# A four-stage convolution kernel: the remainder rows of the convolution stage first and in four banks, and a new order in the snake stage

### What does this kernel compute?

```python
x = x + _L0_conv_ref(_gn(x), codebooks)   # 8 residual codebooks of 512 entries
x = x + _L1_conv_ref(_gn(x), ...)         # "convolution stage" here
x = x + _L2_conv_ref(_gn(x), ...)         # four directional scans, relu(conv1d) row by row
x = x + _L3_conv_ref(_gn(x), ...)         # "snake stage" here
```

```python
q, k, v = jnp.split(hidden, 3, axis=1)
out = irfft2(rfft2(to_patches(q)) * rfft2(to_patches(k)))
out = (out - mu) / jnp.sqrt(var + 1e-05) * ln_w + ln_b
return einsum('bchw,oc->bohw', v * out, w_proj) + b_proj
```

### Which lines change?

In the convolution stage each band now has one bank (0, 1, 6, 7), its two halves in two slots of it. The remainder rows are multiplied first: `rest(n, 0)` writes one slot of each bank, and `rest(n, 1)`, which waits for the first, the other. `conv` then adds the 128-row tiles. Bank 4 (`TURN_BANK`) is for `turn`, bank 5 (`PATCH_BANK`) for `inverse`. TensorE's order is rest(n+1, 0), dft(n), rest(n+1, 1), half of conv(n+1), turn(n-2), the other half, inverse(n), project. VectorE's normalisation and `turn` run one block later than before.

In the snake stage the upper half of the next-but-one image's `offset_conv` moves to the odd pass (sets 7 to 9), the lower half to sets 3 to 5 of the even pass; the steps of the two group norms move between the items accordingly; running sums 3 and 4 go ahead of `join`, and the odd pass's `join` from set 7 to set 4; and the first set of a pass starts on two banks after the first of ScalarE's two copies.

```diff
+CONV_BANKS = (0, 1, 6, 7)
+SLOT = 256
 OUT_BANK = 2
+TURN_BANK, PATCH_BANK = 4, 5
 PIX = PATCH * PATCH
...
+            def rest(n, swap):
+                j, g = divmod(n, G)
+                if swap:
+                    pe.wait_ge(s_rest, START + n + 1)
+                else:
                     pe.wait_ge(s_xi[g], START + loads(g, j))
...
+                    if n == 0:
                         pe.wait_ge(s_direct["act"], START + 4)
                         pe.wait_ge(s_direct["dve"], START + 5)
...
+                for pair in range(2):
+                    if n and not swap:
+                        pe.wait_ge(s_qkv, START + PAIRS * (n - 1) + 2 * pair + 2)
+                    for u in range(2):
+                        py = 2 * pair + (u ^ swap)
+                        rows = slice(PIX * u, PIX * u + REST)
+                        mm = pe.matmul(slot(py, u), xr[rows, g, P * py:P * (py + 1)], wc[rows, 2, :],
+                                       start=(swap == 0), stop=False, skip_group_check=True)
+                if not swap:
+                    mm.then_inc(s_rest, 1)
...
+            def conv(n, pys):
+                g = n % G
+                for py in pys:
+                    for m in range(2):
                         for u in range(2):
                             at = P * (2 * py + u)
...
+                            mm = pe.matmul(slot(py, u), xi[:, m, g, at:at + P], wc[:, m, :],
+                                           start=False, stop=(m == 1), skip_group_check=True)
                     mm.then_inc(s_conv, 1)
...
+            def dft(n):
+                g = n % G
+                pe.wait_ge(s_qkv, START + PAIRS * (n + 1))
+                if n:
+                    pe.wait_ge(s_prod, START + 2 * n)
+                if g == 2 and n > G:
+                    pe.wait_ge(s_biased, START + 2 * (n // G))
+                if n > 2:
+                    pe.wait_ge(s_yt, START + n - 2)
                 for m, at in ((fa, 0), (fb, QC)):
...
+                    if at and n:
+                        pe.wait_ge(s_ln, START + LN_STEPS * (n - 1) + 3)
                     for h in range(2):
                         rows = slice(PIX * h, PIX * (h + 1))
                         pe.matmul(ps[0:PRODS, 2 + 2 * h + (at > 0), :], m[rows, :],
                                   qkv[rows, g, :, at:at + QC], start=True, stop=True).then_inc(s_dft, 1)
...
+            rest(0, 0)
+            rest(0, 1)
+            conv(0, range(PAIRS))
+            for n in range(BLOCKS):
+                if n + 1 < BLOCKS:
+                    rest(n + 1, 0)
+                dft(n)
+                if n + 1 < BLOCKS:
+                    rest(n + 1, 1)
+                    conv(n + 1, (0, 1))
+                if n == LATE:
+                    inverse(n)
+                if n > 1:
+                    turn(n - 2)
+                if n + 1 < BLOCKS:
+                    conv(n + 1, (2, 3))
+                if n != LATE:
+                    inverse(n)
+                if n % G == 1 and n > G:
+                    project(n // G - 1)
+            turn(BLOCKS - 2)
+            turn(BLOCKS - 1)
             project(J - 1)
...
+                if g == 2 and j:
+                    add_bias(j - 1)
+                if n < BLOCKS - 1:
+                    copy_qf(n)
+                    if n:
+                        deviation(n - 1)
+                else:
+                    deviation(n - 1)
+                if (g, j) in DEVIATIONS:
+                    next_deviation(DEVIATIONS[g, j])
+                if n == BLOCKS - 1:
+                    copy_qf(n)
+                if n + 1 < BLOCKS:
+                    copy_qkv(n + 1, (0, 1))
+                if n > 1:
+                    copy_yt(n - 2)
+                if n + 1 < BLOCKS:
+                    copy_qkv(n + 1, (2, 3))
+                if j + 1 < J:
+                    if g == 0:
+                        for i in range(G):
+                            act.wait_ge(s_xi[i], START + loads(i, j))
+                        act.wait_ge(s_xn, START + j + 1)
+                    for k in range(3 * g, min(3 * g + 3, ACT_TAPS)):
+                        lay_tap(nc.scalar.copy, k, j + 1).then_inc(s_xta, 1)
+            copy_yt(BLOCKS - 2)
+            deviation(BLOCKS - 1)
+            copy_yt(BLOCKS - 1)
             add_bias(J - 1)
...
+                if n:
+                    centre(n - 1)
+                if g == 2 and j:
+                    add_output(j - 1)
+                if n:
+                    square_sum(n - 1)
+                if n < BLOCKS - 1:
+                    products(n)
+                if n:
+                    scale(n - 1)
+                if j + 1 < J and g < 2:
+                    for i in range(G):
+                        dve.wait_ge(s_xi[i], START + loads(i, j))
+                    for k in range(ACT_TAPS + 2 * g, ACT_TAPS + 2 * g + 2):
+                        lay_tap(nc.vector.tensor_copy, k, j + 1).then_inc(s_xtd, 1)
+                if (g, j) in MOMENTS:
+                    next_moments(MOMENTS[g, j])
+                if n == BLOCKS - 1:
+                    next_image(J - 2)
+                    products(n)
+                if n:
+                    shift(n - 1)
+                if (g, j) in IMAGES:
+                    next_image(IMAGES[g, j])
+            centre(BLOCKS - 1)
+            square_sum(BLOCKS - 1)
+            scale(BLOCKS - 1)
+            shift(BLOCKS - 1)
+            dve.wait_ge(s_ln, START + LN_STEPS * BLOCKS)
+            dve.wait_ge(s_tr, START + BLOCKS - 1)
+            nc.vector.tensor_tensor(y[3][:], y[2][:], qkv[:, G - 1, :, 2 * QC:3 * QC], ALU.mult).then_inc(s_tail, 1)
             add_output(J - 1)
             dve.wait_ge(s_out, START + PAIRS * J)
...
                     pe.wait_ge(s_term, START + p * NN + 4 * (n + 1))
                 else:
...
+                    for half in range(2):
+                        if p:
+                            pe.wait_ge(s_partial, START + 2 * p - 1 + half)
+                        mm = accumulate(operands, True, False, range(2 * half, 2 * half + 2))
+                else:
+                    mm = accumulate(operands, False, i == len(SETS) - 1)
+                mm.then_inc(s_used if kind == "near" else s_taken, 1)
...
+                    for c in {4: (5, 6), 6: (7,)}.get(i, ()):
                         running_sum(p, c)
                     if p + 1 < PASSES:
                         for c in ({8: (0, 1), 9: (2,)} if h == 0 else {9: (0, 1)}).get(i, ()):
                             running_sum(p + 1, c)
...
+                    if h == 0 and j and j + 1 < J and i in (8, 9):
+                        if i == 8:
+                            pe.wait_ge(s_raw[0], START + 2 * j + 4)
+                        group_average(0, j + 1, i - 8)
+                    if h == 1 and j == 0 and i in (1, 2):
+                        if i == 1:
+                            pe.wait_ge(s_raw[0], START + 4)
+                        group_average(0, 1, i - 1)
+                    if h == 1 and j and i in (0, 1):
+                        if i == 0:
+                            if j + 1 < J:
+                                pe.wait_ge(s_gstd[0], START + j + 2)
+                            else:
+                                pe.wait_ge(s_raw[1], START + 2 * j)
+                        group_average(1, j - 1, i)
                     terms(p, i)
+                    if i == 1:
+                        for c in (3, 4):
+                            running_sum(p, c)
                     if i in OWN_AT:
                         own_rows(p, OWN_AT[i])
                     if h == 0:
                         if i == 1 and j:
...
+                            if j + 1 < J:
+                                pe.wait_ge(s_raw[0], START + 2 * j + 3)
+                            else:
+                                pe.wait_ge(s_raw[1], START + 2 * j - 1)
                             join(p - 1)
...
+                        if j and j + 1 < J and i in (3, 4, 5):
+                            if i == 3:
+                                pe.wait_ge(s_raw[1], START + 2 * j)
+                            offset_conv(j + 1, 1, range(i - 3, i - 2))
+                        if j == 0 and i in (4, 5, 6):
+                            if i == 4:
+                                pe.wait_ge(s_gstd[0], START + 1)
+                            offset_conv(1, 0, range(i - 4, i - 3))
+                        if j == 0 and i in (8, 9):
+                            if i == 8:
+                                pe.wait_ge(s_raw[0], START + 3)
+                            offset_conv(1, 1, range(1) if i == 8 else range(1, 3))
+                    else:
+                        if i == 4:
                             if j:
...
+                                pe.wait_ge(s_gstd[1], START + j)
                             else:
...
+                                pe.wait_ge(s_gstd[0], START + 2)
+                            join(p - 1)
```

(65 more changed lines are left out.)

316 lines of the change are left out of this document (94 added, 222 removed).

### What did one profiled run look like?

How to read it: one execution, slowest core, us unless ns; L and a number is a source line. 1 busy time by engine, 2 the same in 40 slices (tenths; PEclk the granted TensorE clock), 3 DMA queues, 4 the chain that set the end, 5 groups by cost and what they waited for, 6 DMA issues and landing times. The chain is left out here.

```text
span 1387.1 us, 38406 instructions
## 1 busy us (share of the span) xinstructions
PE 1184.3 (85%) x15038; PEld 528.5 (38%) x15038; DVE 1143.0 (82%) x3684; ACT 821.5 (59%) x1075; POOL 908.8 (66%) x689
## 2 busy tenths in 40 slices
PE   4888898989888898989898789999599975887886
PEld 1222222222222222222222356666298951222222
DVE  5899999999999999999999944566655566778785
ACT  2678888888888888888888433443200005536554
POOL 5689988888888888888888323333300009788864
PEclk9699999999999999999999999999899996998988
DMA  7111111111111111111111235532100012202001
GB/s 183 46 48 47 60 47 47 59 58 57 53 49 59 48 56 51 47 60 47 48 48 47 54 82 126 132 80 64 48 4 4 4 39 68 53 3 69 2 17 32
DMA packets 65925, 74.48 MB, mean 54 GB/s; under 512 B 17776, under 2 KB 56048, under 8 KB 65744
## 3 DMA queue, kind: packets, MB, share of 16 engines
q1 hardware_dynamic: 64544, 70.22, 18.8%
q10 hardware_dynamic: 1200, 1.82, 0.5%
HBM read 41.75 MB, written 2.62 MB: 32 GB/s over the span
## 5 line engine op out<-in xcount | busy, mean ns | idle before, releaser
L559 POOL TENSOR_SCALAR l_onehot<-l_ib,c_cols 128x512 bf16<-128x512 uint8 x248 | 384.7, 1564 | 9.5 <-DMA l_ib<-l_indices 9.5
L741 DVE CUSTOM_DVE_ANT_0 l_scored<-ps,l_gain 128x256 f32<-128x256 f32 x1024 | 373.8, 417 | 14.1 <-ACT l_gain L458 13.4
L458 ACT ACTIVATE l_gain<-ps 128x1024 f32<-128x1024 f32 (+1 forms) x320 | 272.6, 852 | 143.5 <-PE ps L301 143.3
L301 PE MATMUL ps<-l_ct_slot,l_res 32*128 32x512 f32 x2048 | 339.6, 606 | 0.0
L709 DVE FIND_INDEX8 l_idx<-l_top,l_scored 128x8 uint16<-128x1024 f32 (+1 forms) x320 | 326.8, 1021 | 0.0
L309 PE MATMUL ps<-l_onehot,l_cbp_slot 128*32 128x512 bf16 x3072 | 213.3, 385 | 10.0 <-DVE l_onehot L758 8.2
L296 PE MATMUL ps<-l_csq,l_row_slot 32*128 32x512 bf16 x1024 | 128.6, 394 | 84.6 <-DVE l_top L741 79.2
L309 PEld LDWEIGHTS ps<-l_onehot,l_cbp_slot 128*32 128x32 bf16 x3072 | 59.5, 96 | 230.1 <-issue 142.8
L416 ACT ACTIVATE l_away<-l_ib,c_cols 128x1024 f16<-128x1024 uint8 x127 | 144.9, 1141 | 1.7 <-DMA l_ib<-l_indices 1.7
L422 ACT ACTIVATE l_onehot<-l_away,c_cols 128x1024 bf16<-128x1024 f16 x127 | 144.7, 1140 | 0.1
L2045 POOL TENSOR_TENSOR l_xpad<-l_ramp,l_bend 128x512 f32<-128x512 f32 x96 | 118.9, 1273 | 33.6 <-ACT l_ramp L1903 33.2
(11 more groups left out here) (227 smaller groups left out, 1824.1 us busy)
## 6 DMA issues: line engine op xcount, KB each, us to landing
l_ib<-l_indices SPq DMA_DIRECT2D x64, 512.0 KB, 3.8
l_xi<-l_xt SPq DMA_DIRECT2D x120, 128.0 KB
l_xi<-l_xz SPq DMA_DIRECT2D x36, 144.2 KB, 3.0
X<-in_x SPq DMA_DIRECT2D x16, 128.0 KB, 6.4
out<-X SPq DMA_DIRECT2D x16, 128.0 KB, 2.1
l_xr<-l_xt SPq DMA_DIRECT2D x30, 64.0 KB
l_ct<-in_codes_t SPq DMA_DIRECT2D x4, 448.0 KB, 11.2
l_ct_slot<-l_ct SPq DMA_DIRECT2D x7, 256.0 KB, 3.8
```

What stands on the lines that cost most here:

```text
L301: pe.matmul(ps[:, at + m, :], res[rows, i, P * tt:P * (tt + 1)], ct_slot[rows, par, :], start=False, stop=True, skip_group_check=True).the ...
L458: nc.scalar.activation(gain[:, at:at + len(tiles), :], ps[:, at:at + len(tiles), PAIRED:], ACT.Relu).then_inc(s_gain, 1)
L559: nc.gpsimd.tensor_scalar(spread(onehot[:, v % 2, g, 0, :]), low(v % 2, g, 1), iota[:, 0:1], None, ALU.is_equal).then_inc(s_near, 1)
L741: nc.vector.tensor_tensor_reduce(out=scored[:, (SLOTS * w + k) % 3, m * PAIRED:(m + 1) * PAIRED], in0=ps[:, at + m, :PAIRED], in1=gain[:, ...
```

### What were the times without the change?

| | us |
|---|---|
| median of three runs | 1387.94 (1382.85 to 1391.35) |
| profiled execution, its time | 1388.88 |
| profiled execution, its span | 1387.1 |
| codebook stage, about | 0 to 783 |
| convolution stage | 784.0 to 994.5 |
| scan stage | 995.0 to 1139.9 |
| snake stage | 1139.9 to 1387.1 |

### What was expected?

TensorE was taken to bound the convolution stage and even snake passes, a VectorE-ScalarE chain the odd ones. Snake gain 19.6 - 3.5 = 16.1, less 1 for convolution: 15 us off 1388.9, 1374 profiled, 1373 median; range 1366 to 1386.

### What happened to the run time?

The edit saved 1.1% of the run time.

The changed kernel takes 1373.98 us, the median of four runs (1367.29 to 1376.75), where the kernel before takes 1389.54 on the same chip (four runs): a ratio of 0.989, 95% interval 0.986 to 0.992. That is 15.6 us less; the forecast was 1373, within 1366 to 1386. The profiled execution took 1376.75, its span is 1374.8.

| us, profiled executions | before | changed | difference | forecast |
|---|---|---|---|---|
| codebook stage | 784.0 | 785.5 | +1.5 | 0 |
| convolution stage | 211.0 | 207.9 | -3.1 | +1 |
| scan stage | 148.0 | 148.1 | +0.1 | 0 |
| snake stage | 244.0 | 233.2 | -10.9 | -16.1 |

A forecast was written before the change was run, and what follows sets the result against it.

The forecast's parts named there:

- the stall: Convolution stage, first image: `dft(1)`'s second half waits 6.9 us for `centre(0)` behind VectorE's tap copies; 1.5 us lost.
- The waits for `qkv` and `prod`: Convolution stage: TensorE's idle ahead of `dft` and `inverse`, 6.3 us, would go, 5.9 of it as gain.
- The bias waits: Convolution stage: `dft` waits for two bias activations behind `project`, 1.4 us twice and 0.65 once, 3.5 in all.
- The wait for `centre`: Convolution stage: `dft`'s second half waits 0.05 us for the block before in some ten blocks, 0.5 in all.
- Work on TensorE is the same: Convolution stage: as many instructions of the same shapes, so no change in their cost was counted.
- The loads: Convolution stage: loads of `xi` asked for 2.9 us earlier; 0 taken, 3 us for each of three images as upper bound.
- The walk: Snake stage: passes stepped through in the new order with prices from trace rows, low clock left out; 19.6 us gained.
- rival (b): Snake stage: six part sums on VectorE each wait for a GpSimd product, up to 7.6 us, total 1381; chance 0.08.
- The clock: Snake stage: TensorE's clock falls to its low level once or twice, 1.7 us each, 2 us taken off.
- rival (a): Snake stage: TensorE's clock falls as often as before, about 11 us over six stretches, total 1382; chance 0.2.
- Rival (c): Snake stage: GpSimd becomes the bound, waiting over 4 us for ramps; nothing gained there, total 1392; chance 0.1.
- Rival (d): Convolution stage's new waits do not arise, or the clock never falls: 3 to 6 us better, 1368; chance 0.14.

The follow-up runs named there:

- the first experiment: The changed kernel with the old snake stage, so only the convolution stage is new: 1384.53 us, 0.9971 of the kernel before.
- the second kernel: The changed kernel with the old convolution stage, so only the snake stage is new: 1375.3 us, 0.9920 of the kernel before.
- the eighth kernel: The changed kernel with `turn` directly behind `inverse` instead of between the halves of `conv`: 1380.62 us, 0.9958 of the kernel before.
- the third: The changed kernel with the first image's tap copies one block later on VectorE and ScalarE: 1362.36 us, 0.9830 of the kernel before.
- the fifth: The changed kernel with VectorE's two part sums as one-input operations, which makes the offsets wrong: 1365.79 us, 0.9845 of the kernel before.
- The second execution: The changed kernel profiled once more with nothing altered: 1376.09 us.

### Why the prediction came out

**The total.** It was forecast at 1373 and came out at 1373.98, and that it fitted so closely is luck: the convolution stage gained where it was forecast to lose, and the snake stage gained too little. The forecast for the profiled execution itself was 1374, and it took 1376.75, 1.5 of it in the codebook stage, which the change leaves alone.

**Convolution stage, forecast +1, measured -3.1.** In the six executions of this code the difference to 211.0 is -0.4 to -3.9, in the runs of the first experiment -4.0. Three stretches, cut at the starts of `dft(2)` and `dft(15)`:

| stretch | before | changed | difference | forecast |
|---|---|---|---|---|
| up to `dft(2)` | 42.2 | 43.4 | +1.2 | +1.5 |
| `dft(2)` to `dft(15)` | 151.0 | 144.7 | -6.3 | -2.3 |
| `dft(15)` to the end | 17.8 | 19.8 | +2.0 | +1.6 |

- The head was right within what it varies by (the old code took 41.0 up to `dft(2)` in the second kernel): VectorE's wait ahead of the tap copies is now 12.36 us and they start at 814.83, 29.3 behind the start of the stage, where before it was 28.4. The forecast left the start where it was; it put the stall at 6.9, and it is 7.84.
- The waits for `qkv` and `prod` of the earlier trace rows went, as forecast. The bias waits were put at 1.4, 1.4 and 0.65 and are 1.26, 1.27 and 0.78. The wait for `centre` was put at 0.05 in ten blocks and is 0.18 in eight of the thirteen.
- The mis-sized term is the first sentence of that part, "Work on TensorE is the same". The instructions are; their prices are not. `turn` fell from 0.66 to 0.44 us with the halves of `conv` on either side of it, each `rest` from 0.85 to 0.75, each half of `conv` from 2.80 to 2.70: 10.88 us of block before, 10.35 now, 0.18 of waiting included. Over thirteen blocks this is 6.9 us, against which the forecast had nothing. With it the middle stretch adds up: -6.3 for the waits that went, -6.9, 3.3 for the biases, 2.0 and 1.65 for the stall told next, 0.35 for loads and -0.5 for four blocks without the wait for `centre` make -6.4, and -6.3 was measured. The eighth kernel shows for `turn` and for the `rest` behind it that the place sets the price (0.16 of the 0.22 us and 0.08 of the 0.10); why it does is not shown, and for `conv`, whose banks changed as well, it wasn't tried alone.
- One stall was not forecast: 2.00 us for `centre` in block 5, since there too the tap copies stand ahead of it and wait for loads; the half `dft` and the `rest` behind it ran at the low clock, which cost 1.2 us more (1.69 us for a half `dft` of 1.12), and the half `conv` behind them another 0.45. The forecast had found this for block 1 alone, though it had the cause in hand. The loads, for which 0 was taken and 3 us an image kept as the bound, made TensorE wait 1.13 us in the head and 0.35 in the middle of the changed kernel, and 3.02 in the third.

**Snake stage, forecast -16.1, measured -10.9.** The walk itself, at full clock, is 224.5; the second kernel, at full clock, took 227.4, and the fifth, with GpSimd's hold taken away, 224.3.

- Passes 2 and 4 were forecast at 24.1 and took 24.3, pass 6 19.7 and took 20.4, pass 7 20.7 and took 20.6. The wait of 3.95 us at the head of the odd pass went.
- Pass 3 was forecast at 23.3, ended by VectorE's last item. It took 24.9 at full clock, and TensorE's last long wait in it was for GpSimd's product, with work up to the end behind it. This is rival (b) in a form that the forecast didn't have: it asked what happens to VectorE's part sums if they meet GpSimd's products and priced them from the earlier trace rows. That price was right: the six sums of the changed kernel took 1.41, 2.06, 1.28, 1.28, 1.50 and 1.27, 8.8 us where 1.3 and 1.5 in each of three passes make 8.4. What it left at nothing was the other side: GpSimd, which in the walk was late for set 3 only, was held for 1.84 us a pass and came late for set 6. The rule of the Trainium skill, "SBUF — State Buffer", section "Who interferes with whom", names both sides: whoever issues first has the shared ports for its whole instruction. The traces agree, with VectorE first in pass 3 (GpSimd held) and GpSimd first at the second sum of pass 1, 2.06 us, and in the eighth kernel (VectorE held). The forecast cited it for one side alone.
- The clock was put at one to two falls of 1.7 us, 2 us in all. The profiled execution had three, at the heads of passes 2, 3 and 4, worth 3.9 us; with 1.9 more in passes 0 and 1 and in the tail the stage lost 5.8 us against the second kernel. The second execution lost 4.2. The idle times ahead of passes 2 and 4 (1.47 us) were named in the forecast, the one ahead of pass 3 (1.08) was not, and that of pass 7 (put at 2.3, measured 1.69) had no fall. Between none and three falls after pass 1 were seen in six executions of this stage, so the 2 us fit some executions and not others. The profiled one came half-way to rival (a), which had six.
- Rival (c) did not: in pass 3 GpSimd waits 0.91 us for ramps, where the earlier trace rows had 5.0, and the walk had 1. Rival (d) did not come true either: the new waits of the convolution stage did arise, and it came out better for the prices of `turn`, `rest` and `conv`.

The predicted total was thus right by 1 us with a convolution stage that was 4 too dear and a snake stage 5 too cheap. The runs with one stage each show it (1 us forecast and -4.0 measured, -16.1 and -11.1); the sum alone would not have.

### What carries over to other kernels?

Price a small instruction by its neighbours: four transposes cost 0.44 us between full-height matmuls and 0.59 to 0.66 beside instructions on fewer rows, and a block that is repeated sixteen times turns this into the largest term of the stage. Where VectorE reads two SBUF operands, ask what GpSimd is doing at that moment and how much slack each of the two has, and charge the hold to the one that comes second. Where an order is changed so that an instruction stands behind a wait for loads, look for that wait in every image; here moving the tap copies by one block took 6.9 us off the stage in its profile, more than any other single edit.

### What was not expected of the hardware?

- An operation on 128x8 elements with a scalar (`l_mean`) takes 0.17 us alone and 1.25 when a GpSimd product has begun 0.04 us ahead of it; it ends with the product, in ten of the eighth kernel's sixteen blocks.
- Two executions of one program had their clock falls in different passes (2, 3 and 4; 1 and 4), with the same idle times of 1.1 to 1.6 us ahead; a fall cost 1.0 to 1.6 us of its pass.
- An order that makes TensorE wait on itself 0.25 us in each block was 9 us faster by the ratios, 3.7 of them in the profile's convolution stage; the rest is in the snake stage, where this execution had no fall of the clock after pass 1, and is not explained further.
